# First layer of a four-layer megakernel: two expert chunks beside each scan state in place of four beside every second one, with a third up bank

### What does this kernel compute?

```python
x = L0_attn_x                                   # (4, 512, 128)
xn = _layernorm(x, axis=-1)
# _L0_attn_ref: INNER = 256, STATE = 16
def step(h, inp):
    x_t, dt_t, B_t, C_t = inp
    dA = jnp.exp(dt_t[:, :, None] * A[None, :, :])
    dB = dt_t[:, :, None] * B_t[:, None, :]
    h = dA * h + dB * x_t[:, :, None]
    y = jnp.einsum('bds,bs->bd', h, C_t) + D * x_t
    return (h, y)
...
y = y * jax.nn.silu(z)
return y @ out_w.T + out_b
# _L0_ffn_ref: E = 8, K = 2, FF = 512
h = jax.nn.gelu(jnp.einsum('btd,edf->ebtf', x, w1) + b1[:, None, None, :], approximate=False)
y = jnp.einsum('ebtf,efd->ebtd', h, w2) + b2[:, None, None, :]
output = jnp.einsum('ebtd,bte->btd', y, comb)
...
s = _L0_attn_ref(xn, ...)
g = _silu(_L0_ffn_ref(xn, ...))
x = x + s * g                                   # then layers 1, 2 and 3 in the same form
```

### What does the change do?

Each state now has an item `f` of two chunks (`PER_STATE` is 4 * 8 * 4 // 64 = 2) where every second state had one of four. In a state's step `f` comes right behind the state, ahead of the decays. The up matmuls rotate over three PSUM banks, 1, 2 and `UP`, and so wait for the Gelu of three chunks before, not of two. The last down, scale and add of an expert, and items of the tail, move by up to a state. The first `f` waits for all nine reads of the head's banks, not for four, since bank 1 is one of the head's. The work itself is the same.

```diff
--- before.py
+++ after.py
@@ -342,6 +342,7 @@
 RING = 4
 HIDDEN = 8
 EXPERTS = NB * E0
+PER_STATE = NB * E0 * 4 // STATES
 
 
 def schedule(l):
@@ -400,7 +401,7 @@
 HEAD0_AT = {0: (("hx", 0),), 1: (("hx", 1),), 2: (("hx", 2),), 3: (("hx", 3),), 4: (("cv", 0), ("hz", 0)), 5: (("cv", 1),),
             6: (("xv", 0),), 7: (("gate", 0), ("zs", 0)), 8: (("ge", 0), ("dt", 0)), 9: (("dt", 1), ("cw", 0)),
             10: (("br", 0), ("mb0", 0)), 12: (("hl", 0),), 13: (("ds", 0),)}
-TAIL0_AT = {0: ("yg",), 1: ("op",), 2: ("cb",), 4: ("nm",), 5: ("tr",)}
+TAIL0_AT = {0: ("yg",), 1: ("op",), 3: ("cb",), 5: ("nm",), 6: ("tr",)}
 HEAD0_FIRST = [("hx", c) for c in range(4)] + [("cv", 0), ("cv", 1), ("gate", 0), ("hz", 0), ("xv", 0), ("zs", 0),
                ("dt", 0), ("dt", 1), ("br", 0), ("ge", 0), ("hl", 0), ("cw", 0), ("ds", 0)]
 HEAD0_USES = 9
@@ -416,33 +417,23 @@
             out.append(("s", 0, b, n))
             if n == 0:
                 out += [("mb0", 0, 0, 0), ("mb1", 0, 0, 0)]
+            if s % 2 == 0 and n:
+                out.append(("sc", 0, (n // 2 - 1) // E0, n // 2 - 1))
+            out.append(("f" if n + 1 < STATES else "fl", 0, (n + 1) // NST, n + 1))
             if s % 2 == 0 and n + 2 < STATES:
                 out.append(("da", 0, (n + 2) // NST, n + 2))
             if b:
                 out += [(what, 0, b - 1, 0) for what in TAIL0_AT.get(s, ())]
-                if s == 3:
-                    out.append(("mb1", 0, b, 0))
-            if s % 2 == 1 and s < 15:
-                out.append(("sc", 0, n // 2 // E0, n // 2))
-            elif s % 2 == 1:
-                out.append(("sc", 0, b, n // 2))
+            if b and s == 4:
+                out += [("mb1", 0, b, 0), ("ac", 0, b, n // 2 - 2)]
+            elif s % 2 == 1 and n > 1 and (s != 3 or not b):
+                out.append(("ac", 0, (n // 2 - 1) // E0, n // 2 - 1))
+            if b and s == 1:
+                out.append(("tg", 0, b - 1, 0))
             if b + 1 < NB:
                 out += [(what, 0, b + 1, k) for what, k in HEAD0_AT.get(s, ())]
-            m = n // 2 + 1
-            if s % 2 == 0 and m < EXPERTS:
-                out.append(("f", 0, m // E0, m))
-            elif s % 2 == 0 and m == EXPERTS:
-                out.append(("fl", 0, b, 0))
-            if b and s == 0:
-                out.append(("ac", 0, b - 1, n // 2 - 1))
-                out.append(("tg", 0, b - 1, 0))
-            elif s % 2 == 0 and s > 3:
-                out.append(("ac", 0, b, n // 2 - 1))
-                if s == 4:
-                    out.insert(len(out) - 1, ("ac", 0, b, n // 2 - 2))
-            if b == NB - 1 and s == 14:
-                out.append(follow[0])
-    out += [("ac", 0, b, EXPERTS - 1)] + follow[1:2] + [("tg", 0, b, 0), ("yg", 0, b, 0), ("op", 0, b, 0)] + follow[2:3] + [("cb", 0, b, 0)] + follow[3:4]
+    out += [follow[0], ("sc", 0, b, EXPERTS - 1), ("ac", 0, b, EXPERTS - 1), follow[1], ("tg", 0, b, 0), ("yg", 0, b, 0), ("op", 0, b, 0)]
+    out += follow[2:3] + [("cb", 0, b, 0)] + follow[3:4]
     out += [("nm", 0, b, 0), ("tr", 0, b, 0)]
     return out + follow[4:]
 
@@ -806,7 +797,7 @@
             return sum(len(g) for g in DG[l][:f + 1])
 
         def up_bank(l, f):
-            return (2, UP)[f % 2] if l == 0 else UP
+            return (1, 2, UP)[f % 3] if l == 0 else UP
 
         def mixture_of(l, b):
             return ps[:, PV, :].rearrange("p (j d) -> p j d", j=TB) if l == 0 else faccs[b % 2][:, :, :]
@@ -879,18 +870,18 @@
                     mm.then_inc(q[l, "y_ready"], 1)
 
 
-            def expert_up(m):
-                for n in range(4 * m, 4 * m + 4):
-                    if n >= 2:
-                        pe.wait_ge(q[0, "hidden_ready"], n)
+            def expert_up(k):
+                for n in range(PER_STATE * k, PER_STATE * (k + 1)):
+                    if n >= 3:
+                        pe.wait_ge(q[0, "hidden_ready"], n - 1)
                     f = n % NF[0]
                     pe.matmul(ps[:, up_bank(0, n), :], W(0, "w1")[:, P * f:P * (f + 1)], tokens(n // NF[0]),
                               start=True, stop=True).then_inc(q[0, "up_ready"], 1)
 
-            def expert_down(m):
-                if m:
-                    pe.wait_ge(q[0, "y_free"], m + 1)
-                for n in range(4 * m, 4 * m + 4):
+            def expert_down(k):
+                for n in range(PER_STATE * k, PER_STATE * (k + 1)):
+                    if n and n % 4 == 0:
+                        pe.wait_ge(q[0, "y_free"], n // 4 + 1)
                     pe.wait_ge(q[0, "hidden_ready"], n + 2)
                     f = n % NF[0]
                     for j in range(TB):
@@ -1237,13 +1228,13 @@
                     elif what == "f" and l == 0:
                         if n == 0:
                             pe.wait_ge(s_experts, 16)
-                            pe.wait_ge(q[0, "head_seen"], 4)
+                            pe.wait_ge(q[0, "head_seen"], HEAD0_USES)
                             pe.wait_ge(xnt_ready[before[l]], NB + 1)
                         expert_up(n)
                         if n:
                             expert_down(n - 1)
                     elif what == "fl" and l == 0:
-                        expert_down(EXPERTS - 1)
+                        expert_down(n - 1)
                     elif what == "q":
                         if n == 0 and b == 0:
                             pe.wait_ge(s_w[l], all_in[l])
@@ -1362,8 +1353,8 @@
                 else:
                     act.activation(gd[:, 1, :], gd[:, 0, :], ACT.Exp).then_inc(q[l, "gate_exp"], 1)
 
-            def expert_hidden(m):
-                for n in range(4 * m, 4 * m + 4):
+            def expert_hidden(k):
+                for n in range(PER_STATE * k, PER_STATE * (k + 1)):
                     act.wait_ge(q[0, "up_ready"], n + 1)
                     if n >= HIDDEN:
                         act.wait_ge(q[0, "y_ready"], n - HIDDEN + 2)
```

### What does the profiler show before the change?

One profiled execution on the slowest core, in us unless ns is written; L12 is line 12 of the kernel. 1 busy time (PEld: TensorE's weight loads), 2 busy tenths in 40 slices (PEclk: granted clock), 3 DMA queues, 4 the chain that ended last, 5 costly groups with the idle time before them and its releaser, 6 DMA issues.

```text
span 2127.3 us, 24038 instructions
## 1 busy us (share of the span) xinstructions
PE 1622.4 (76%) x8656; PEld 793.8 (37%) x8656; DVE 1178.6 (55%) x2372; ACT 1016.8 (48%) x1658; POOL 215.1 (10%) x152
## 2 busy tenths in 40 slices
PE   5877878877779889888886767777687577686886
PEld 2444445444445445444443222322222322221442
DVE  4676696659665564755763423223222777674532
ACT  4666665666404223132235767666575023332576
POOL 1241151322100000000000000000000000000003
PEclk8988999988879999999997767667566568876899
DMA  4322232225121001010033301203010022021002
GB/s 168 89 61 60 50 89 62 54 48 179 36 79 46 16 17 45 1 47 15 2 105 115 94 29 45 64 16 100 15 52 23 26 76 58 29 57 54 1 2 65
DMA packets 91621, 116.30 MB, mean 55 GB/s; under 512 B 10096, under 2 KB 71536, under 8 KB 91120
## 3 DMA queue, kind: packets, MB, share of 16 engines
q1 hardware_dynamic: 89808, 110.05, 18.1%
q0 software_dynamic: 1696, 4.72, 0.7%
HBM read 83.27 MB, written 31.46 MB: 54 GB/s over the span
## 4 chain that ended last, share of the span: by engine, by line
PE 39%; DVE 18%; ACT 10%; issue 3%; DMA 1%; SPq 1%; POOL 0%; DVEq 0%; POOLq 0%; ACTq 0%
PE ps L1158 8%; PE ps L865 5%; DVE neg_max L1913 4%; PE ps L876 4%; PE ps L864 4%; ACT scratch L1507 3%; ACT ps L1489 2%; PE ps L1071 2%; PE ps L1022 2%; DVE gated L1684 2%; DVE hidden L1688 2%; ACT tanh L1388 1%; DVE mixture_sum L1710 1%; PE ps L1126 1%; ACT weights_even L1507 1%
## 5 line engine op out<-in xcount | busy, mean ns | idle before, releaser
L1507 ACT ACTIVATE scratch<-ps 128x1024 f32<-128x1024 f32 x272 | 274.3, 1020 | 235.4 <-PE ps L1132 61.6
L1913 DVE TENSOR_REDUCE neg_max<-ps 128x2 f32<-128x1024 f32 (+2 forms) x224 | 232.1, 1067 | 101.4 <-PE ps L1071 100.1
L887 PE MATMUL ps<-xnt,weights_even 128*128 128x512 f32 x256 | 153.0, 729 | 109.3 <-ACT hidden L1371 61.4
L1158 PE MATMUL ps<-scratch,values 128*32 128x512 f32 (+3 forms) x1280 | 186.1, 667 | 11.2 <-ACT scratch L1507 5.6
L1388 ACT ACTIVATE tanh<-ps 128x512 f32<-128x512 f32 x88 | 52.5, 597 | 285.4 <-PE ps L865 285.4
L1489 ACT ACTIVATE ps<-ps 128x512 f32<-128x512 f32 x256 | 150.8, 589 | 59.8 <-PE ps L1117 59.8
L1774 DVE TENSOR_TENSOR_SCAN scratch<-scratch 128x512 f32<-128x512 f32 x128 | 157.4, 1268 | 0.2 <-ACT scratch L1460 0.2
L1684 DVE SCALAR_TENSOR_TENSOR gated<-tanh,ps 128x512 f32<-128x512 f32 x88 | 60.3, 686 | 156.4 <-ACT tanh L1388 156.4
L1926 DVE COPY head_out<-ps 128x512 f32<-128x512 f32 x48 | 33.0, 688 | 190.8 <-PE ps L1158 190.5
L887 PEld LDWEIGHTS ps<-xnt,weights_even 128*128 128x128 f32 x256 | 53.6, 223 | 190.4 <-ACT hidden L1371 80.9
L864 PE MATMUL ps<-xnt,weights_odd 128*128 128x512 f32 x176 | 107.0, 692 | 12.9 <-DVE hidden L1688 8.7
(11 more groups left out here) (316 smaller groups left out, 2917.7 us busy)
## 6 DMA issues: line engine op xcount, KB each, us to landing
scratch<-state_rows SPq DMA_DIRECT2D x64, 512.0 KB, 4.8
scratch<-parts_scratch SPq DMA_DIRECT2D x288, 96.0 KB, 2.3
parts_scratch<-weights_even SPq DMA_DIRECT2D x168, 128.0 KB, 2.4
weights_odd<-in_l SPq DMA_DIRECT2D x8, 519.5 KB, 6.5
weights_even<-in_l SPq DMA_DIRECT2D x1, 4096.0 KB, 16.0
weights_odd<-in_l SPq DMA_DIRECT2D x1, 4096.0 KB, 15.0
parts_scratch<-gated SPq DMA_DIRECT2D x15, 128.0 KB, 2.4
slots_scratch<-head_out SPq DMA_DIRECT2D x5, 256.0 KB, 5.2
```

What stands on the lines that cost most here:

```text
L887: pe.matmul(ps[:, up_bank(0, n), :], W(0, "w1")[:, P * f:P * (f + 1)], tokens(n // NF[0]), start=True, stop=True).then_inc(q[0, "up_ready" ...
L1158: mm = pe.matmul(ps[32 * i:32 * i + 32, PV, q0:q0 + n], lhs, buf[:, slot, col:col + n], start=first_, stop=True, skip_group_check=True)
L1507: act.activation(dst, src, ACT.Exp).then_inc(q[l, "exp_done"], 1)
L1913: ins = dve.tensor_reduce(dst, ps[:, base:base + 2, col:col + n], AX.X, ALU.max, negate=True)
```

### What were the times without the change?

| | us |
|---|---|
| median of 3 runs | 2130.77 |
| lowest, highest | 2128.14, 2136.76 |
| the profiled execution | 2129.06 |
| its span | 2127.3 |

### What was predicted before the run?

PE was taken as the busiest engine in the first layer's states, idle mainly in one wait on Gelus, with DVE the next limit. 75 + 15 - 5 = 85 us off 2131 gave 2046 us, between 2000 and 2090.

### What happened to the run time?

Faster: a run takes 4.7% less time than it did.

| | before | after |
|---|---|---|
| median, us | 2129.45 (4 runs) | 2029.94 (4 runs) |
| lowest to highest, us | 2127.99 to 2136.76 | 2026.70 to 2033.62 |
| profiled execution, its span, us | 2129.06, 2127.3 | 2028.62, 2026.8 |
| ratio, 95% interval | | 0.9527 [0.9498, 0.9555] |

The change takes 99.5 us off the median. By its profiled execution the first layer's states run from 45.4 to 471.1 us, where they ran from 46.8 to 577.9 us: 425.7 us in place of 531.1, 105.4 us less. The rest of the span is 4.9 us longer (1601.1 for 1596.2 us).

What follows compares the result with a forecast made beforehand.

Steps and rivals of the forecast that it cites:

- The size of the waits: First layer's states: of 109 us in which PE waits for a bank that a Gelu must free, 75 us go.
- 34 us left over: First layer's states: the part of the 109 us kept for block boundaries and places where PE now meets DVE.
- the next limit: First layer's states: DVE, 386 us busy and with waits of its own on PE at each boundary, limits next.
- The clock: First layer's states: a steadier PE lifts the granted clock from 0.90 toward 1.00; some 4% of 423 us, 15 us.
- paced by the Gelus and at a slow clock: PE's next four records after a 4.65 us wait in the timeline: 3.50 us, put down to both.
- Which part of the change did it: First layer: Gelus ahead of decays, two up chunks a state and three banks together let ups need only earlier Gelus.
- What was given back: Last expert's down, scale and add behind the last state, and first chunk waiting for the head: about 5 us back.
- The way to the other side: Half a microsecond of new waiting at each of 64 states, 32 us atop merely moved waits: about 2160 us; slower at 0.04.

### Why was the prediction right, and 15 us short of the gain?

The forecast was 2046 us (2000 to 2090); 2029.9 us was measured, 99.5 us saved where 85 were forecast. The kernel keeps four engines in step by one list; in the first layer PE (TensorE) was the busiest of them and stood idle for 109 of 531 us.

**The main cause, shown.** Nearly all of PE's idle time was one wait: an up matmul needs a PSUM bank that a Gelu on ACT (ScalarE) must read first, and the Gelus of four chunks stood behind four exponentials and two table loads. The change cut this wait from 109.3 to 6.6 us. One wait of 10.5 us among the 109.3 us is of another kind: PE stands there before the first scan, while the first decays are made, and most of it lies ahead of the states. Without it the wait was 98.8 us, 3.3 us in each of 30 experts. Three runs show that it was the cause. With only 61 table loads taken away (by making the Gelu an exponential, so that the experts compute something else) and everything else as before, these 98.8 us fell to 32.1 us and the kernel took 2038.1 us, where the kernel before took 2136.1 us beside it. With only the decays moved behind the Gelus, they fell to 34.7 us and the kernel took 2048.5 us. With the finer grain, two chunks beside each state, and the items that moved along with it, but two banks and the decays still first, they fell to 31.2 us and the kernel took 2039.6 us.

**The size of the waits: right.** The prediction took 75 of the 109 us as gone. PE's idle time fell by 108.9 - 33.4 = 75.5 us. It also foretold 34 us left over where PE meets DVE (VectorE) and at block boundaries: 33.4 us are left, of them 23.0 us on DVE, which is now busy for 89% of the stretch, and for 80.7 of its last 81.1 us. So DVE did become the next limit, as foretold, above all in the last block. The 6.6 us of waits on a Gelu are three of 2.2 us, one near the end of each of the first three blocks. The prediction's reading that 109 of 111 us of idle time were this one wait was a little too high: the 10.5 us at the start lie for the most part ahead of the states. They were moved and not removed: PE now waits 10.0 us there for the first of the experts' mixing weights, which DVE copies out for it.

**The clock: right in its direction, half of its size.** The prediction gave 15 us to a higher granted clock. PE's busy time for the same work fell from 422.2 to 392.3 us, by 29.9 us. This is the term that was mis-sized, and the step that made the forecast 15 us too high: it took some 4% of PE's busy time, where 7% was to be had. The clock stood at 0.90 over the first layer's states before, and the runs line up: 83 us of idle time go with 0.92 and 412 us busy, 51 us with 0.96 and 396 us, 33 to 46 us with 0.95 to 0.97 and 390 to 398 us. Busy time times granted clock is 375 to 380 us in the two kernels and the six others that were run, so it is the clock that moved and not the work. Nearly all of it is in the matmuls that stand right behind the wait (busy us, mean ns, idle time before them), the up matmuls before and after:

```profile
L887 PE MATMUL ps<-xnt,weights_even 128*128 128x512 f32 x256 | 153.0, 729 | 109.3 <-ACT hidden L1371 61.4
L878 PE MATMUL ps<-xnt,weights_even 128*128 128x512 f32 x256 | 127.2, 619 | 7.4 <-ACT gated L1362 6.6
```

That is 25.8 of the 29.9 us. The granted clock of the kernel before shows the fall at one wait, which ends at 248.61 us (from and to, length, busy time and instructions of each engine, and, third from the right, the granted clock):

```profile
242.00:243.96 1.96, 1.96 (x5) 0.57 (x3) 1.24 (x2) 1.94 (x3) 0.00 (x0) 1.00 0.00 0
248.61:252.11 3.50, 3.50 (x5) 1.51 (x6) 0.00 (x0) 1.21 (x2) 1.26 (x1) 0.55 0.41 125
250.00:251.00 1.00, 1.00 (x2) 0.34 (x1) 0.00 (x0) 0.56 (x1) 0.00 (x0) 0.50 0.52 182
```

The weight loads just ahead of and behind it say the same (start, us, instructions):

```profile
242.94 0.19 PEld L887 LDWEIGHTS ps<-xnt,weights_even 128*128 128x128 f32 x1 [0.24 <-issue]
...
250.20 0.34 PEld L887 LDWEIGHTS ps<-xnt,weights_even 128*128 128x128 f32 x1 [0.52 <-issue]
...
251.05 0.34 PEld L897 LDWEIGHTS ps<-weights_even,gated 128*128 128x128 f32 x1 [0.52 <-issue]
```

A load of the same size takes 0.19 us before PE stood still for 4.65 us, and 0.34 us after, at 0.50, the lower of the two levels, 1.2 GHz. The prediction read the four up records behind this wait, 3.50 us, as paced by the Gelus and at a slow clock; the loads at 250.20 and 251.05 us follow at 0.85 us with no Gelu named, against 0.43 us ahead of the wait, so it was the clock. Such a wait is paid twice, once while PE stands and once in the work behind it. Not every wait was: four such records took 1.98 us behind 12 of the 31 waits and 2.4 to 3.8 us behind the other 19, and the length of the wait alone does not sort them (2.27 us of wait stands once ahead of 1.98 us and once ahead of 3.58 us). The Trainium skill, "TensorE: Matmul & The Clock Gate", section Part 1: The HAM clock gate, says that the gate follows how busy the engine has lately been; by that rule, the trace agrees.

**Which part of the change did it: named too broadly.** The prediction gave the gain to three parts together, order, grain and a third bank. The third bank has no share in it that can be measured: the change without it took 2028.2 us. Alone it was worth 27 us: PE then goes one chunk further before the same wait, 0.9 us for each expert, and its clock rises to 0.92. The finer grain, with the items moved along with it, gives 90 us without the other two and the order 81 us alone; they don't add, as both take away the same wait. Grain was the stronger by 10.9 us of the first layer's stretch (436.5 against 447.4 us). The likely reason, not tested by itself, is that it also puts the down matmuls of one state and the addition of another between two sets of ups: in the changed kernel's timeline PE comes to the next two ups 7.3 us after the last two, and ACT has its 5.1 us of decays and loads (1.28 + 2.56 + 1.28) done in that time. The change without the new order took 2027.7 us, with 18.1 us of waits on the Gelus and a stretch 5.0 us longer. The tail and the scaling moved in every run with the finer grain, so what that move did by itself stays open.

**What was given back: 5 us forecast, 4.9 us in the profile, and not shown.** From the end of the last scan to the turning of the last block's result, the time grew from 19.2 to 21.5 us: PE adds the last state 3.2 us after that scan, where it did so 0.6 us after it, since the last expert's sum now stands ahead of this addition and waits 1.8 us for ACT's scaling. What lies behind that is 3.9 us longer and what lies ahead of the states 1.4 us shorter. The time outside the states moved over 19 us among these kernels, with no edit to the layers that make up most of it, so only the 2.4 us of the tail can be put down to the change, and they were only read from one pair of traces.

**The way to the other side did not come.** New waits of half a microsecond at every state would have been 32 us atop the old ones; PE's waits on DVE's products are 14 of at most 2.1 us, 12.1 us in all, those on ACT's scaling three of 1.1 us, and the old ones went.

### What carries over to other kernels?

When a busy engine waits for a bank, look at what the engine that frees the bank does ahead of it in its own program order; here 5.1 us of loads and exponentials, once per four chunks, cost 3.3 us a time, and moving two lines of the schedule brought back four fifths of what the whole change did. More banks let the engine run one item further and then it stops at the same place: here order and grain were worth three times as much. Count a removed wait on PE with the clock that it gives back, here 30 us beside 75 us of idle time.

### What did the runs show of the hardware that was not expected?

Taking 78 us of table loads off ACT, an engine that was busy for only 62% of the stretch, shortened the kernel by 98 us (2136.1 to 2038.1 us, medians of the same chip). By the profiles 88.8 us of it are in the first layer's stretch: 65.0 us of PE's idle time and 23.8 us of its busy time, which fell from 422.2 to 398.4 us as the granted clock rose from 0.90 to 0.95. So more than the removed time came back, through an engine from which nothing was taken.

A table load showed as 1.283 us and nothing more. In the timeline of the kernel before, one load sits between two activations without a gap:

```profile
242.01 0.68 ACT L1424 ACTIVATE weights_odd<-ps,small_l 128x512 f32<-128x512 f32 x1
...
242.71 1.28 ACT L1460 ACT_TABLE_LOAD   x1
...
244.00 2.56 ACT L1460 ACTIVATE scratch<-scratch,small_l 128x512 f32<-128x512 f32 x4
```

The Trainium skill, "ScalarE: Activation LUTs", section What ACT_TABLE_LOAD costs, states about 1283 ns for the load and about 1380 ns more for a drain. The load's figure agrees with the trace; the drain does not appear here, the next activation starting 0.01 us behind the load, and the measurement decides.
